# Half of the second layer's weighted sum as three fp16 products, and the adjacency brought in as bf16 by GpSimd's queue

## The chip, the cores and the metric

The kernel runs on one core of one Trainium2 chip. The metric is the device time of one execution in microseconds (us); where several executions are given, the median stands.

## The reference

Two graph-attention layers stand one after the other, each with a residual and a layer norm. There are N = 4096 nodes with 128 features; the adjacency is a 4096 x 4096 int32 matrix.

```python
x = layernorm(x + layer0(x, W, a, adj))
x = layernorm(x + layer1(x, ks, adj))

def layer0(x, W, a, adj):
    h = x @ W
    e = leaky_relu((h @ a[:128])[:, None] + (h @ a[128:])[None, :], 0.2)
    valid = (adj > 0) & (h.sum(1) != 0)[None, :]
    att = softmax(where(valid, e, -1e9), axis=1), zero where not valid
    L = valid.sum(1)
    attention = where(att >= 1e-4, att, 0) * L[:, None], rows with max <= 1e-4 zero
    return elu(h + attention @ h)

def layer1(q, ks, adj):
    s = leaky_relu(q @ ks.T, 0.2)
    return softmax(where(adj > 0, s, -9e15), axis=1) @ ks
```

## The kernel before

The rows are cut into 32 tiles of 128 rows. One tile's attention row block is 128 x 4096; it is made, masked, raised to exponentials, transposed on TensorE in 32 blocks of 128 x 128, copied from PSUM to SBUF, and then multiplied block by block with h (layer 0) or ks (layer 1). Every engine has its own hand-written list of work; engines meet only through counting semaphores (`wait_ge`), and each engine works strictly down its list.

All lists are made of slots. In slot t the engines work on layer 0 of tile t and on layer 1 of tile u = t - 1, and VectorE finishes tile w = t - 2. Work is cut into four chunks of 1024 columns (c = 0..3), and PSUM holds three such chunks at a time (`work`, slots 0 to 2). The lists of one slot are, in order:

- TensorE: `score(u, 3)`; `turn0(t, 0..3)` (transposes of layer 0's exponentials, L211); `sum0(t, 0..3)` (L307); `turn1(u, 0..3)` (transposes of layer 1's exponentials, L211); `sum1(u, 0)`, `sum1(u, 1)` (L326); `turn_q(t)` (L332); `sum1(u, 2)`, `sum1(u, 3)`; `score(t, 0..2)` (fp16 products of q and ks, L286 to L291).
- ScalarE: `bend1(u, 2..3)` (leaky relu of the scores out of PSUM, L400); `copy0(t, 0..3)`; `raise1`, `raise0` (exponentials); `copy1(u, 0)`, `copy1(u, 1)` (layer 1's transposed exponentials from PSUM to `att1T`, L412); `elu_exp(t)`; `copy1(u, 2)`; `raise0(t+1, 1)`; `q_high_part(t)` (L422); `copy1(u, 3)`; `bend0(t+2)` (L380); `bend1(t, 0..1)`.
- VectorE: `mask1(u, 0..3)` (L570); `offset1(u)` (L576); `build_mask(t+2)` (L477); `finish1(w)` (L582 to L593); `coefficient(t)`; `mask0(t+2)` (L483, L488); `residual0(t)` (L537, L540); `elu(t)` (L547 to L554); `normalise0(t)` (L561); `offset0(t+2)`; `threshold0(t+1)`; `q_low_part(t)` (L566); `cut(t+1, 0..1)` (L516); `normalise1(w)`.
- GpSimd: `deviation1(w)`, `deviation0(t)`, the two reciprocal roots of the layer norms.
- SP's queue: the next tile's adjacency (`adj_sb`, 2 MB as int32), the next x tile, and the output.

Before slot 0 stands a prologue: x is loaded in four chunks, transposed, multiplied with W; then d, s, kT (ks transposed as an fp16 pair high and low) and h are made, and tiles 0 and 1 are masked.

Every matrix product in fp32 is two instructions on TensorE, so the 32 blocks of a tile's sum are 64 matmuls in the trace; a transpose is one. The buffer that takes the loaded adjacency also takes the masked product of L483 in its first half (`mask_and_zero`), so a tile's adjacency can be loaded only after L488 of the tile before (`masked0`).

Of the kernel before, what the change touches and what calls it, by code (L numbers as in the profile page):

```python
# [1 line left out]

# [25 lines left out]
def graph_layers(nc, x, adj, W, a, ks, out):  # L28
# [14 lines left out]
    with ExitStack() as ctx:  # L43
        def sb(name, shape, dt=F32):
            return ctx.enter_context(nc.sbuf_tensor(name, shape, dt))
# [7 lines left out]
        def sem2(name):  # L53
            return [sem(name + "_even"), sem(name + "_odd")]

        adj_sb = sb("adj_sb", [P, N], I32)
        mask = [sb(f"mask{i}", [P, N], BF16) for i in range(MASKS)]
        att0 = pair("att0_", [P, N])
        att1 = sb("att1", [P, N])
# [4 lines left out]
        k_all = sb("k_all", [P, BLOCKS, D])  # L64
        kT = sb("kT", [P, 2, N], F16)
        zero_cols = sb("zero_cols", [P, N], BF16)

        mask_and_zero = adj_sb[:, 0:HALF].bitcast(BF16)


        x_all = att0[1][:, :].rearrange("p (b d) -> p b d", d=D)
        xT = att1
        hT = att0T

        ident = sb("ident", [P, P])
# [33 lines left out]
        rstd0 = pair("rstd0", [P, 1])  # L109
        x1 = pair("x1", [P, D])  # L110
        qT = sb("qT", [P, 2, P], F16)
        res1 = pair("res1", [P, D])
        stat1 = pair("stat1", [P, 6])
        mv1 = pair("mv1", [P, 2])
# [7 lines left out]
        acc0 = bank6[:, 0:D]  # L122
        qT_ps = bank6[:, D:2 * D]
        s_ps = bank6[:, 2 * D:2 * D + TILES]
        acc1 = bank7[:, 0:D]


        xall_in = [sem(f"xall_in{c}") for c in range(CHUNKS)]
# [42 lines left out]
        @block.sync  # L171
        def _(sp):
            x_blocks = x.rearrange("(b p) d -> p b d", p=P)
            for c in range(CHUNKS):
                part = slice(c * PER, (c + 1) * PER)
                sp.dma_start(x_all[:, part, :], x_blocks[:, part, :]).then_inc(xall_in[c], 16)
                if c == 0:
                    sp.dma_start(w_sb[:, :], W).then_inc(small_in, 16)
                    for i in range(2):
                        sp.dma_start(a_sb[:, i:i + 1], a[i * D:(i + 1) * D, :]).then_inc(small_in, 16)  # L180
            sp.dma_start(adj_sb[:, :], adj_rows[0]).then_inc(adj_in, 16)
            sp.dma_start(k_all[:, :, :], ks.rearrange("(b p) d -> p b d", p=P)).then_inc(kall_in, 16)
            sp.dma_start(x_sb[0][:, :], x_rows[0]).then_inc(x_in[0], 16)
            sp.dma_start(x_sb[1][:, :], x_rows[1]).then_inc(x_in[1], 16)
            sp.wait_ge(masked0, 1)
            sp.dma_start(adj_sb[:, :], adj_rows[1]).then_inc(adj_in, 16)
            sp.wait_ge(masked0, 2)
            sp.dma_start(adj_sb[:, :], adj_rows[2]).then_inc(adj_in, 16)

            def slot(t):  # L190
                if t + 3 < TILES:
                    sp.wait_ge(masked0, t + 3)
                    sp.dma_start(adj_sb[:, :], adj_rows[t + 3]).then_inc(adj_in, 16)
# [12 lines left out]

        @block.tensor
        def _(pe):
# [42 lines left out]
                make_d(c)  # L251
            pe.wait_ge(s_ready, 1)
            make_s(range(2, TILES))
            pe.wait_ge(kall_in, 16)
            for c in range(CHUNKS):
                if c < 3:
                    pe.wait_ge(d_ready, c + 6)
                    pe.wait_ge(zero_found, c + 6)
                else:
                    pe.wait_ge(kT_low, 1)  # L260
                turn(K_AT + c, c, lambda b: k_all[:, b, :]).then_inc(k_turned, 1)
            for c in range(CHUNKS):
                if c < 3:
                    pe.wait_ge(kT_low, c + 2)
# [8 lines left out]
            def score(t, c):  # L273
                if c == 0:
                    pe.wait_ge(q_high, t + 1)
                    pe.wait_ge(q_low, t + 1)
                if c == 3:
                    pe.wait_ge(bent1, 4 * t + 1)
                elif t > 0:
# [12 lines left out]
                mm.then_inc(scored, 1)  # L292
# [18 lines left out]
            def turn1(u, c, layer0):  # L311
                pe.wait_ge(exp1, 2 * u + 1 + c // 2)
                if c == 3:
                    pe.wait_ge(copied1, 4 * u + 1)
                elif layer0:
                    pe.wait_ge(copied0, 4 * (u + 1) + c + 2)
                else:
                    pe.wait_ge(bent1, 4 * u + 4)
                turn((2, 0, 1, 2)[c], c, lambda b: att1[:, b * P:(b + 1) * P]).then_inc(turned1, 1)

            def sum1(u, c):
                pe.wait_ge(copied1, 4 * u + c + 1)
                if c == 0 and u > 0:
                    pe.wait_ge(res1_ready, u)
                for k in range(c * PER, (c + 1) * PER):
                    mm = pe.matmul(acc1, att1T[:, k * P:(k + 1) * P], k_all[:, k, :], start=(k == 0),  # L326
                                   stop=(k == BLOCKS - 1))
                mm.then_inc(summed1, 1)

            def turn_q(t):  # L330
# [30 lines left out]
        def _(act):  # L361
# [46 lines left out]
            def copy1(u, c):  # L408
                act.wait_ge(turned1, 4 * u + c + 1)
                if u > 0:  # L410
                    act.wait_ge(summed1, 4 * (u - 1) + c + 1)
                nc.scalar.copy(att1T[:, cols(c)], work[:, (2, 0, 1, 2)[c], :]).then_inc(copied1, 1)  # L412

            def elu_exp(t):
                act.wait_ge(y_neg_ready, t + 1)
# [56 lines left out]
        def _(dve):  # L472
# [100 lines left out]

            def offset1(u):
                dve.wait_ge(masked1, 4 * u + 4)
                nc.vector.tensor_reduce(bias1[u % 2][:, :], top1[u % 2][:, :], AX.X, ALU.max,  # L576
                                        negate=True).then_inc(bias1_ready, 1)

            def finish1(w):
                p = w % 2  # L580
# [7 lines left out]
                nc.vector.scalar_tensor_tensor(res1[p][:, :], acc1, rz1[p][:, :], x1[p][:, :], ALU.mult,  # L588
                                               ALU.add).then_inc(res1_ready, 1)
# [42 lines left out]
            def slot(t):  # L632
# [33 lines left out]
        def _(pool):  # L666
# [45 lines left out]
```

## Time and profile before

| What | Value |
|---|---|
| time, median of 3 runs | 949.72 us (949.38 to 950.56) |
| the profiled execution: its time | 949.38 us |
| the profiled execution: its span, first to last instruction | 947.6 us |
| TensorE matmul busy | 907.8 us, 96% of the span |
| ScalarE busy | 779.9 us, 82% |
| VectorE busy | 753.2 us, 79% |
| chain that ended last | TensorE 92% |

The profiled execution's time is 1.8 us more than its span. Busy shares are means over a prologue of some 95 us, 31 equal slots, and a tail; what a change is worth is read from one slot.

### The profile page before, as it was taken

The page shows a single profiled execution, that of the slowest core. Times are in us where ns is not written, and L with a number is a line of the kernel's source. Part 1 is how long each engine was busy: PE and PEld are TensorE (multiplying, and loading weights), DVE is VectorE, ACT ScalarE, POOL GpSimd, SP SyncE. Part 2 cuts the span into 40 slices and gives each one's busy share as a digit, 9 for nine tenths or more (in the row PEclk, how much of TensorE's full clock was granted, in tenths as well). Part 3 has the DMA queues.
Part 4 walks back from the last instruction along what each step waited for, and adds up shares of the span by engine and source line. Part 5 has one row for each costly group of instructions (what it writes and reads, how often), then busy time and mean ns, then how long its engine had stood idle before and what let it go on. Part 6 is the DMA issues. An engine that isn't in the chain of part 4 may idle for free.

```text
span 947.6 us, 17708 instructions
## 1 busy us (share of the span) xinstructions
PE 907.8 (96%) x7152; PEld 802.8 (85%) x7152; DVE 753.2 (79%) x1231; ACT 779.9 (82%) x793; POOL 52.0 (5%) x136
## 2 busy tenths in 40 slices
PE   7954999999999999999999999999999999999996
PEld 4744888888899888888899888888899888888895
DVE  1575888888888898888888898888888898888422
ACT  4345989888898988988898898988898899988754
POOL 0000000000000000000000000000000000000000
PEclk9777999999999999999999999999999999999998
DMA  8204212222222112222222112222222112220000
GB/s 274 68 21 138 93 44 95 95 95 95 96 93 91 48 61 90 95 95 95 96 92 95 56 56 84 95 96 95 95 95 93 67 43 85 95 96 7 4 3 7
DMA packets 19537, 76.70 MB, mean 81 GB/s; under 512 B 1920, under 2 KB 14336, under 8 KB 15360
## 3 DMA queue, kind: packets, MB, share of 16 engines
q1 hardware_dynamic: 19456, 75.57, 22.7%
q8 instruction: 57, 0.93, 0.4%
q14 instruction: 24, 0.20, 0.1%
HBM read 73.47 MB, written 2.10 MB: 80 GB/s over the span
## 4 chain that ended last, share of the span: by engine, by line
PE 92%; DVE 3%; DMA 2%; issue 1%; ACT 1%; SPq 0%; POOL 0%; POOLq 0%; DVEq 0%; ACTq 0%
PE work L211 24%; PE bank L326 24%; PE bank L307 23%; PE work L286 6%; PE work L287 6%; PE work L291 6%; DMA adj_sb<-adj 2%; DVE att L488 1%; PE work L217 1%; PE work L218 1%; PE work L239 1%; DVE adj_sb L483 1%; DMA att<-x 1%; DVE mask L477 0%; ACT att L387 0%
## 5 line engine op out<-in xcount | busy, mean ns | idle before, releaser
L211 PE MATMUL work<-ident,att 128*128 128x128 f32 x2080 | 246.2, 278 | 20.7 <-ACT att0T L394 8.3
L211 PEld LDWEIGHTS work<-ident,att 128*128 128x128 f32 x2080 | 237.1, 143 | 28.4 <-issue 13.9
L326 PE MATMUL bank<-k_all,att1T 128*128 128x128 f32 x2048 | 237.3, 275 | 0.0
L307 PE MATMUL bank<-h_all,att0T 128*128 128x128 f32 x2048 | 235.1, 276 | 0.0
L326 PEld LDWEIGHTS bank<-k_all,att1T 128*128 128x128 f32 x2048 | 233.6, 192 | 0.0
L307 PEld LDWEIGHTS bank<-h_all,att0T 128*128 128x128 f32 x2048 | 232.5, 193 | 0.0
L570 DVE CUSTOM_DVE_ANT_0 att<-att,mask 128x1024 f32<-128x1024 f32 x128 | 156.8, 1225 | 28.0 <-ACT att L400 22.0
L400 ACT ACTIVATE att<-work 128x1024 f32<-128x1024 f32 x128 | 131.1, 1024 | 33.5 <-PE work L291 33.5
L412 ACT COPY att1T<-work 128x1024 f32<-128x1024 f32 x128 | 126.2, 1012 | 30.7 <-PE work L211 30.7
L516 DVE SCALAR_TENSOR_TENSOR att<-att,cut 128x2048 f32<-128x2048 f32 x64 | 147.4, 2345 | 0.0
L488 DVE CUSTOM_DVE_ANT_0 att<-adj_sb,d_all 128x4096 f32<-128x4096 bf16 x32 | 141.6, 4425 | 1.1
L380 ACT ACTIVATE att<-att,s_all 128x4096 f32<-128x4096 f32 x32 | 119.1, 3722 | 14.9 <-DVE top L488 14.9
L405 ACT ACTIVATE att<-att,bias 128x2048 f32<-128x2048 f32 x64 | 130.0, 2033 | 1.5 <-DVE bias L576 1.5
L387 ACT ACTIVATE att<-att,bias 128x2048 f32<-128x2048 f32 x64 | 129.0, 2016 | 0.0
L394 ACT COPY att0T<-work 128x1024 f32<-128x1024 f32 x128 | 120.3, 1036 | 0.3 <-PE work L211 0.3
L286 PE MATMUL work<-kT,qT 128*128 128x512 f16 x256 | 97.8, 382 | 0.7 <-ACT qT L422 0.7
L287 PE MATMUL work<-kT,qT 128*128 128x512 f16 x256 | 97.8, 382 | 0.0
L477 DVE TENSOR_SCALAR mask<-adj_sb 128x4096 bf16<-128x4096 int32 x32 | 73.4, 2294 | 25.5 <-DMA adj_sb<-adj 25.2
L291 PE MATMUL work<-kT,qT 128*128 128x512 f16 x256 | 76.6, 381 | 0.0
L483 DVE TENSOR_TENSOR adj_sb<-mask,zero_cols 128x4096 bf16<-128x4096 bf16 x32 | 73.0, 2283 | 0.0
L291 PEld LDWEIGHTS work<-kT,qT 128*128 128x128 f16 x256 | 25.2, 98 | 30.5 <-issue 0.5
L286 PEld LDWEIGHTS work<-kT,qT 128*128 128x128 f16 x256 | 25.3, 99 | 27.9 <-ACT qT L422 1.0
(69 smaller groups left out, 442.4 us busy)
## 6 DMA issues: line engine op xcount, KB each, us to landing
adj_sb<-adj SPq DMA_DIRECT2D x32, 2048.0 KB, 8.5
att<-x SPq DMA_DIRECT2D x4, 512.0 KB, 5.8
x_sb<-x SPq DMA_DIRECT2D x32, 64.0 KB, 7.4
out<-x SPq DMA_DIRECT2D x32, 64.0 KB, 1.5
w_sb<-W SPq DMA_DIRECT2D x1, 64.0 KB, 3.7
a_sb<-a SPq DMA_DIRECT2D x2, 0.5 KB, 3.6
k_all<-ks SPq DMA_DIRECT2D x1, 0.5 KB, 15.7
```

The source lines that it names most:

```text
L211: mm = pe.transpose(work[:, n % SLOTS, b * P:(b + 1) * P], source(c * PER + b), ident[:, :])
L286: pe.matmul(o, qT[:, 0, :], kT[:, 0, part], start=True, stop=False)
L287: pe.matmul(o, qT[:, 0, :], kT[:, 1, part], start=False, stop=False)
L291: mm = pe.matmul(o, qT[:, 1, :], kT[:, 0, part], start=False, stop=True)
L307: mm = pe.matmul(acc0, att0T[:, k * P:(k + 1) * P], h_all[:, k, :], start=(k == 0), stop=(k == BLOCKS - 1))
L326: mm = pe.matmul(acc1, att1T[:, k * P:(k + 1) * P], k_all[:, k, :], start=(k == 0), stop=(k == BLOCKS - 1))
L387: nc.scalar.activation(b, b, ACT.Exp, bias=bias0[f % 2][:, :], accum_out=z0[f % 2][:, k:k + 1]).then_inc(exp0, 1)
L400: nc.scalar.activation(att1[:, cols(c)], work[:, c % SLOTS, :], ACT.Prelu, alpha=SLOPE).then_inc(bent1, 1)
L405: nc.scalar.activation(att1[:, half(k)], att1[:, half(k)], ACT.Exp, bias=bias1[u % 2][:, :], accum_out=z1[u % 2][:, k:k + 1]).then_inc(exp ...
L488: nc.vector.tensor_tensor_reduce(att0[p][:, :], mask_and_zero, d_all[:, :], 1.0, -NO_ROW_MAX, ALU.add, ALU.max, top0[p][:, :]).then_inc(ma ...
L516: nc.vector.scalar_tensor_tensor(b, b, cut0[p][:, :], b, ALU.is_ge, ALU.mult).then_inc(cut_done, 1)
L570: nc.vector.tensor_tensor_reduce(att1[:, cols(c)], att1[:, cols(c)], mask[u % MASKS][:, cols(c)], 1.0, -3.0e38, ALU.add, ALU.max, top1[u % ...
```

## The change

- `adj_sb` becomes bf16. Its loads leave SP's queue and are issued by GpSimd (`load_adj`), which turns int32 into bf16 on the way. `load_adj(t+3)` stands between `deviation1(t-2)` and `deviation0(t)` on GpSimd's list. The first load is issued at the program's start.
- ks lies in two buffers: blocks 0 to 15 (`k_first`, which shares the memory of `att1T`) and 16 to 31 (`k_rest`). The first 16 blocks are split on VectorE into an fp16 high part and an fp16 remainder, side by side (`k_parts`).
- For chunks 0 and 1, `copy1` writes the transposed exponentials as fp16 (`high1T`), and a new VectorE step `low_part1` subtracts that from PSUM and writes the fp16 remainder (`low1T`). For each of these 16 blocks `sum1` does one fp16 product of 256 columns (high times both parts of ks) and one of 128 columns (remainder times high part), where two fp32 matmuls of 128 columns stood. Chunks 2 and 3 stay as they are.
- The exponentials of layer 1 get a factor of 1024 (`LIFT`), one more small VectorE instruction in `offset1`; `finish1` needs a second multiply-add since the accumulator has two halves.

```diff
-        adj_sb = sb("adj_sb", [P, N], I32)
+        adj_sb = sb("adj_sb", [P, N], BF16)
...
-            sp.dma_start(adj_sb[:, :], adj_rows[0]).then_inc(adj_in, 16)
-            sp.dma_start(k_all[:, :, :], ks.rearrange("(b p) d -> p b d", p=P)).then_inc(kall_in, 16)
+            sp.dma_start(k_first, k_blocks[:, 0:BLOCKS // 2, :]).then_inc(kall_in, 16)
+            sp.dma_start(k_rest[:, :, :], k_blocks[:, BLOCKS // 2:BLOCKS, :]).then_inc(kall_in, 16)
...
             def turn1(u, c, layer0):
                 pe.wait_ge(exp1, 2 * u + 1 + c // 2)
                 if c == 3:
-                    pe.wait_ge(copied1, 4 * u + 1)
+                    pe.wait_ge(low1, 2 * u + 1)
...
+                if c < 2:
+                    pe.wait_ge(low1, 2 * u + c + 1)
                 for k in range(c * PER, (c + 1) * PER):
-                    mm = pe.matmul(acc1, att1T[:, k * P:(k + 1) * P], k_all[:, k, :], start=(k == 0),
-                                   stop=(k == BLOCKS - 1))
+                    if c < 2:
+                        part = slice(k * P, (k + 1) * P)
+                        pe.matmul(acc1, high1T[:, part], k_parts[:, k, :], start=(k == 0), stop=False)
+                        mm = pe.matmul(acc1[:, 0:D], low1T[:, part], k_parts[:, k, 0:D], start=False, stop=False)
...
+            def low_part1(u, c):
+                dve.wait_ge(copied1, 4 * u + c + 1)
+                nc.vector.tensor_tensor(low1T[:, cols(c)], work[:, (2, 0)[c], :], high1T[:, cols(c)],
+                                        ALU.subtract).then_inc(low1, 1)
...
+            nc.vector.tensor_copy(k_parts[:, :, 0:D], k_first).then_inc(k_high, 1)
+            dve.wait_ge(k_high, 1)
+            nc.vector.tensor_tensor(k_parts[:, :, D:2 * D], k_first, k_parts[:, :, 0:D], ALU.subtract).then_inc(k_low, 1)
...
                 if layer0:
                     residual0(t)
+                if layer1:
+                    low_part1(u, 0)
+                if layer0:
                     elu(t)
+                if layer1:
+                    low_part1(u, 1)
+                if layer0:
                     normalise0(t)
...
+            def load_adj(f):
+                if f > 0:
+                    pool.wait_ge(masked0, f)
+                nc.gpsimd.dma_start(adj_sb[:, :], adj_rows[f]).then_inc(adj_in, 16)
+
+            for f in range(3):
+                load_adj(f)
```

On VectorE, from `residual0(t)` to `normalise0(t)` of one slot, this stood before (y and y_neg are residual0, low to mv are elu, x is the normalised tile):

```order
L537 SCALAR_TENSOR_TENSOR y<-bank,coef,h_all 128x128 [waits summed0,coef0_ready]
L540 TENSOR_SCALAR y_neg<-y 128x128 [waits y_ready]
L547 TENSOR_TENSOR low<-y_exp,x_sb 128x128 [waits x_in_even,y_exp_ready]
L549 SCALAR_TENSOR_TENSOR res<-y,low 128x128 [waits low0_ready]
L552 BN_STATS stat<-res 128x6 [waits res0_ready]
L554 BN_AGGR mv<-stat 128x2 [waits stat0_ready]
L561 TENSOR_SCALAR x<-res,mv,rstd 128x128 [waits res1_ready,rstd0_ready]
```

And this stands at the same place now (line numbers of the changed kernel; the two rows that write att1T are `low_part1`):

```order
L556 SCALAR_TENSOR_TENSOR y<-bank,coef,h_all 128x128 [waits summed0,coef0_ready]
L559 TENSOR_SCALAR y_neg<-y 128x128 [waits y_ready]
L604 TENSOR_TENSOR att1T<-work,att1T 128x1024 [waits copied1]
L566 TENSOR_TENSOR low<-y_exp,x_sb 128x128 [waits x_in_even,y_exp_ready]
L568 SCALAR_TENSOR_TENSOR res<-y,low 128x128 [waits low0_ready]
L571 BN_STATS stat<-res 128x6 [waits res0_ready]
L573 BN_AGGR mv<-stat 128x2 [waits stat0_ready]
L604 TENSOR_TENSOR att1T<-work,att1T 128x1024 [waits copied1]
L580 TENSOR_SCALAR x<-res,mv,rstd 128x128 [waits res1_ready,rstd0_ready]
```

The two subtractions stand behind `mask0(t+2)` and `residual0(t)`, one ahead of `elu(t)` and one behind it. On TensorE, the end of `turn1(u, 2..3)` and the start of `sum1(u, 0)` now read:

```order
L216 MATMUL work<-ident,att 128x128 [waits copied0,exp1]
L216 MATMUL work<-ident,att 128x128 x7
L216 MATMUL work<-ident,att 128x128 [waits low1,exp1]
L216 MATMUL work<-ident,att 128x128 x7
L339 MATMUL bank<-k_parts,att1T 128x256 [waits low1,res1_ready,copied1]
L340 MATMUL bank<-k_parts,att1T 128x128
```

`turn1(u, 3)`, `sum1(u, 0)` and, eight pairs later, `sum1(u, 1)` now wait on VectorE's count `low1`; the first two waited on ScalarE's `copied1` before, and everything behind them on TensorE's list waits with them. On GpSimd one slot's list now has the load in the middle:

```order
L734 TENSOR_SCALAR var<-mv 128x1 [waits mv1_ready]
L736 TENSOR_TENSOR rstd<-var,minus_half 128x1 [waits var1_ready]
L718 DMA adj_sb<-adj 128x4096 [waits masked0]
L726 TENSOR_SCALAR var<-mv 128x1 [waits mv0_ready]
L728 TENSOR_TENSOR rstd<-var,minus_half 128x1 [waits var0_ready]
```

The load stands between the two pairs, ahead of the pair that `normalise0(t)` waits for.

## Rows read from the trace of the kernel before

**Rows 1.** The page: busy time by engine; the last chain's shares.
```profile
PE 907.8 (96%) x7152; PEld 802.8 (85%) x7152; DVE 753.2 (79%) x1231; ACT 779.9 (82%) x793; POOL 52.0 (5%) x136
...
PE 92%; DVE 3%; DMA 2%; issue 1%; ACT 1%; SPq 0%; POOL 0%; POOLq 0%; DVEq 0%; ACTq 0%
```

**Rows 2.** The chain in order of time, one slot: start us, us, what.
```profile
420.74 3.49 PE work L211 x32
...
434.87 3.57 PE bank L326 x32
...
438.55 3.57 PE bank L326 x32
442.12 0.21 PE work L286
...
447.31 3.49 PE work L211 x32
```

**Rows 3.** Groups of instructions by line: busy us, mean ns | idle before.
```profile
L477 DVE TENSOR_SCALAR mask<-adj_sb 128x4096 bf16<-128x4096 int32 x32 | 73.4, 2294 | 25.5 <-DMA adj_sb<-adj 25.2 <-issue 0.3
...
L286 PEld LDWEIGHTS work<-kT,qT 128*128 128x128 f16 x256 | 25.3, 99 | 27.9 <-ACT qT L422 1.0 <-issue 0.8
...
L588 DVE SCALAR_TENSOR_TENSOR res<-bank,rz,x 128x128 f32<-128x128 f32 x32 | 11.2, 351 | 12.2 <-PE bank L326 10.7 <-DVE rz L585 0.5
...
L623 DVE TENSOR_TENSOR kT<-work,kT 128x1024 f16<-128x1024 f32 x4 | 4.7, 1218 | 0.8 <-ACT kT L427 0.8
```

**Rows 4.** Timeline of one slot, 471 to 498 us: start, duration, engine, instruction [idle before].
```profile
471.08 1.23 DVE L570 CUSTOM_DVE_ANT_0 att<-att,mask 128x1024 f32<-128x1024 f32 x1 [0.55 <-ACT att L400]
...
476.32 2.29 DVE L477 TENSOR_SCALAR mask<-adj_sb 128x4096 bf16<-128x4096 int32 x1
...
478.52 0.21 DVE L582 TENSOR_SCALAR z_sum<-z 128x1 f32<-128x1 f32 x1
...
485.42 1.93 ACT L412 COPY att1T<-work 128x1024 f32<-128x1024 f32 x2 [0.90 <-PE work L211]
...
487.12 0.33 SPq L193 DMA_DIRECT2D adj_sb<-adj  x1
487.39 0.23 DVE L540 TENSOR_SCALAR y_neg<-y 128x128 f32<-128x128 f32 x1
...
487.99 0.29 DVE L547 TENSOR_TENSOR low<-y_exp,x_sb 128x128 f32<-128x128 f32 x1 [0.38 <-ACT y_exp L416]
...
488.98 0.18 DVE L554 BATCH_NORM_AGGREGATE mv<-stat 128x2 f32<-128x6 f32 x1
...
490.15 0.35 DVE L561 TENSOR_SCALAR x<-res,mv,rstd 128x128 f32<-128x128 f32 x1 [1.00 <-POOL rstd L680]
...
491.42 0.27 PE L332 MATMUL bank<-ident,x 128*128 128x128 f32 x1
...
492.02 0.29 DVE L566 TENSOR_TENSOR qT<-bank,qT 128x128 f16<-128x128 f32 x1 [0.77 <-ACT qT L422]
...
497.65 1.22 DVE L570 CUSTOM_DVE_ANT_0 att<-att,mask 128x1024 f32<-128x1024 f32 x1 [0.56 <-ACT att L400]
```

**Rows 5.** Timeline of the prologue.
```profile
6.09 1.59 SPq L181 DMA_DIRECT2D adj_sb<-adj  x1
...
11.54 1.55 PEld L211 LDWEIGHTS work<-ident,att 128*128 128x128 f32 x8 [0.18 <-DMA att<-x]
...
60.71 0.21 DVE L507 TENSOR_SCALAR cut<-z 128x1 f32<-128x1 f32 x1 [2.75 <-ACT att L387]
...
77.12 1.94 PE L211 MATMUL work<-ident,att 128*128 128x128 f32 x8 [8.35 <-ACT att0T L394]
```

**Rows 6.** The chain in order of time, the prologue.
```profile
41.93 8.15 DMA adj_sb<-adj
```

**Rows 7.** Stretches: length, busy us (count) of PE, PEld, DVE, ACT, POOL; PE clock; DMA share, GB/s.
```profile
75.30:78.70 3.40, 1.58 (x8) 1.61 (x9) 0.00 (x0) 3.40 (x5) 0.00 (x0) 0.50 0.94 390
400.00:426.57 26.57, 26.57 (x220) 23.77 (x219) 23.37 (x40) 23.69 (x25) 1.59 (x4) 1.00 0.24 85
```

More of the change, by code:

```diff
@@ L1 @@
+import math
 from contextlib import ExitStack
@@ L16 @@
 NO_ROW_MAX = 2.0 ** 50
+LIFT = 10.0 * math.log(2.0)
 ROUND = 1.5 * 2.0 ** 23
@@ L63, in graph_layers @@
         h_all = sb("h_all", [P, BLOCKS, D])
-        k_all = sb("k_all", [P, BLOCKS, D])
+        k_rest = sb("k_rest", [P, BLOCKS // 2, D])
+        k_parts = sb("k_parts", [P, BLOCKS // 2, 2 * D], F16)
         kT = sb("kT", [P, 2, N], F16)
+        high1T = att1T[:, 0:HALF // 2].bitcast(F16)
+        low1T = att1T[:, HALF // 2:HALF].bitcast(F16)
         zero_cols = sb("zero_cols", [P, N], BF16)
-        mask_and_zero = adj_sb[:, 0:HALF].bitcast(BF16)
+        mask_and_zero = adj_sb[:, :]
         x_all = att0[1][:, :].rearrange("p (b d) -> p b d", d=D)
         xT = att1
+        k_first = att1T[:, 0:HALF].rearrange("p (b d) -> p b d", d=D)
         hT = att0T
@@ L95, in graph_layers @@
         top1 = pair("top1", [P, CHUNKS])
+        neg1 = pair("neg1", [P, 1])
         bias1 = pair("bias1", [P, 1])
@@ L111, in graph_layers @@
         qT = sb("qT", [P, 2, P], F16)
+        res1_half = pair("res1_half", [P, D])
         res1 = pair("res1", [P, D])
@@ L124, in graph_layers @@
         s_ps = bank6[:, 2 * D:2 * D + TILES]
-        acc1 = bank7[:, 0:D]
+        acc1 = bank7[:, 0:2 * D]
         xall_in = [sem(f"xall_in{c}") for c in range(CHUNKS)]
@@ L155, in graph_layers @@
         turned1, copied1, summed1 = sem("turned1"), sem("copied1"), sem("summed1")
+        k_high, k_low, neg1_ready, low1, res1_half_ready = (
+            sem("k_high"), sem("k_low"), sem("neg1_ready"), sem("low1"), sem("res1_half_ready"))
         z1_summed, rz1_ready, res1_ready = sem("z1_summed"), sem("rz1_ready"), sem("res1_ready")
@@ L253, in _ @@
             make_s(range(2, TILES))
-            pe.wait_ge(kall_in, 16)
+            pe.wait_ge(kall_in, 32)
             for c in range(CHUNKS):
@@ L260, in _ @@
                     pe.wait_ge(kT_low, 1)
-                turn(K_AT + c, c, lambda b: k_all[:, b, :]).then_inc(k_turned, 1)
+                turn(K_AT + c, c, lambda b: k_first[:, b, :] if b < BLOCKS // 2 else k_rest[:, b - BLOCKS // 2, :]).then_inc(k_turned, 1)
             for c in range(CHUNKS):
@@ L278, in score @@
                     pe.wait_ge(bent1, 4 * t + 1)
+                elif t > 0 and c == 0:
+                    pe.wait_ge(low1, 2 * (t - 1) + 2)
                 elif t > 0:
@@ L324, in sum1 @@
                     pe.wait_ge(res1_ready, u)
+                if c < 2:
+                    if u == 0:
+                        pe.wait_ge(k_low, 1)
+                    pe.wait_ge(low1, 2 * u + c + 1)
                 for k in range(c * PER, (c + 1) * PER):
-                    mm = pe.matmul(acc1, att1T[:, k * P:(k + 1) * P], k_all[:, k, :], start=(k == 0),
-                                   stop=(k == BLOCKS - 1))
+                    if c < 2:
+                        part = slice(k * P, (k + 1) * P)
+                        pe.matmul(acc1, high1T[:, part], k_parts[:, k, :], start=(k == 0), stop=False)
+                        mm = pe.matmul(acc1[:, 0:D], low1T[:, part], k_parts[:, k, 0:D], start=False, stop=False)
+                    else:
+                        mm = pe.matmul(acc1[:, 0:D], att1T[:, k * P:(k + 1) * P], k_rest[:, k - BLOCKS // 2, :],
+                                       start=False, stop=(k == BLOCKS - 1))
                 mm.then_inc(summed1, 1)
@@ L411, in copy1 @@
                     act.wait_ge(summed1, 4 * (u - 1) + c + 1)
-                nc.scalar.copy(att1T[:, cols(c)], work[:, (2, 0, 1, 2)[c], :]).then_inc(copied1, 1)
+                else:
+                    act.wait_ge(k_low, 1)
+                to = high1T[:, cols(c)] if c < 2 else att1T[:, cols(c)]
+                nc.scalar.copy(to, work[:, (2, 0, 1, 2)[c], :]).then_inc(copied1, 1)
             def elu_exp(t):
@@ L575, in offset1 @@
                 dve.wait_ge(masked1, 4 * u + 4)
-                nc.vector.tensor_reduce(bias1[u % 2][:, :], top1[u % 2][:, :], AX.X, ALU.max,
-                                        negate=True).then_inc(bias1_ready, 1)
+                nc.vector.tensor_reduce(neg1[u % 2][:, :], top1[u % 2][:, :], AX.X, ALU.max,
+                                        negate=True).then_inc(neg1_ready, 1)
+                dve.wait_ge(neg1_ready, u + 1)
+                nc.vector.tensor_scalar(bias1[u % 2][:, :], neg1[u % 2][:, :], LIFT, None,
+                                        ALU.add).then_inc(bias1_ready, 1)
+            def low_part1(u, c):
+                dve.wait_ge(copied1, 4 * u + c + 1)
+                nc.vector.tensor_tensor(low1T[:, cols(c)], work[:, (2, 0)[c], :], high1T[:, cols(c)],
+                                        ALU.subtract).then_inc(low1, 1)
             def finish1(w):
@@ L587, in finish1 @@
                 dve.wait_ge(summed1, 4 * w + 4)
-                nc.vector.scalar_tensor_tensor(res1[p][:, :], acc1, rz1[p][:, :], x1[p][:, :], ALU.mult,
-                                               ALU.add).then_inc(res1_ready, 1)
+                nc.vector.scalar_tensor_tensor(res1_half[p][:, :], acc1[:, 0:D], rz1[p][:, :], x1[p][:, :], ALU.mult,
+                                               ALU.add).then_inc(res1_half_ready, 1)
+                dve.wait_ge(res1_half_ready, w + 1)
+                nc.vector.scalar_tensor_tensor(res1[p][:, :], acc1[:, D:2 * D], rz1[p][:, :], res1_half[p][:, :],
+                                               ALU.mult, ALU.add).then_inc(res1_ready, 1)
                 dve.wait_ge(res1_ready, w + 1)
@@ L693, in _ @@
                     deviation1(t - 2)
+                if t + 3 < TILES:
+                    load_adj(t + 3)
                 if t < TILES:
```

8 lines of the change are left out of this document (1 added, 7 removed).

## The prediction

> **What bounds the kernel now.** I read the page first, then the chain in order of time, then one slot's timeline. The page gives TensorE 96% busy and 92% of the last chain [rows 1]. In the chain by time a slot of the middle is TensorE without a gap: transposes at 420.74, the next slot's at 447.31, so 26.57 us [rows 2]; the same 26.57 us hold 26.57 us of matmul at a granted clock of 1.00, with VectorE busy 23.37 and ScalarE 23.69 [rows 7]. So TensorE bounds, and VectorE has only some 3 us to spare, in four waits: 0.38 for y_exp, 1.00 for GpSimd's root, 0.77 for q_high, 0.56 for bend1 [rows 4]. Those waits matter here, since the change takes TensorE's work and gives work to VectorE.
>
> **TensorE's part.** Of fp32, 64 instructions for 32 blocks take 2 x 3.57 = 7.14 us [rows 2], 223 ns a block. The 24 fp16 products of 512 columns run from 442.12 to 447.31 [rows 2], 216 ns each, so 256 and 128 columns take 108 and 54 ns if the columns alone set the pace: 162 ns a block. The upper bound is a weight load that a 54 ns product cannot cover: an fp16 load shows 99 ns [rows 3], 108 + 99 = 207. The row is a latency and part of it should overlap, so I take the middle, 185 ns: 1.48 us for a chunk of 8 blocks (1.30 to 1.66). Sixteen blocks then save 16 x 38 = 0.61 us a slot (0.26 to 0.98), and TensorE's own work falls to 25.96 us. The Trainium skill ("TensorE: Matmul & The Clock Gate", section on the back-to-back issue gap) states about 81 ns for each load-and-product pair of 128 columns in a sustained stream, against some 56 ns for a product alone. By it a block would take 108 + 81 = 189 ns and the forecast would be about 977 us; no row of the kernel before has a 128-column fp16 product to judge it by.
>
> **VectorE's part, per slot.** The two subtractions have a row of their own form, fp32 from PSUM less fp16, to fp16, 128 x 1024: 1.22 us [rows 3]; +2.44. The mask step on bf16 instead of int32 has no row. It takes 2.20 us from its start to the next instruction's [rows 4]; bounds are no gain, and half, if two bytes an element double the pace. I take half, -1.10, since input and output then are both 2 bytes wide; the other end is a rival. The factor 1024 is one small instruction, +0.21 (as the 128x1 one at 478.52 [rows 4]); the second multiply-add is +0.35 [rows 3]. Net +1.9: VectorE goes from 23.4 to 25.3 us busy in a slot. That alone would still fit. The order does not let it.
>
> **The loop through the first subtraction.** Count from mask1(u, 0) at 471.08 to the next one at 497.65, 26.57 later [rows 4]. All times below are from that start.
> - y_neg stood at 16.31 (487.39). Ahead of it now lie -1.10, +0.21 and +0.35: 15.8. VectorE has no wait on this stretch to absorb anything.
> - The first subtraction starts at 16.0 and ends at 17.2. Its input is the first of the two copies that ran from 485.42 for 1.93, done near 15.3; the second's, done at 16.27, is there too.
> - turn1(u, 3) now waits for it. Eight transposes at 109 ns (3.49 / 32 [rows 2]) end at 18.1, sum1(u, 0) at 19.6.
> - elu stands behind the subtraction: low at 17.2 instead of 16.91, the aggregate 0.99 later (488.98 less 487.99) at 18.2. The second subtraction runs 18.3 to 19.5, mostly in the 1.00 us that VectorE waited for GpSimd, so it costs VectorE almost nothing; but sum1(u, 1) may not start before 19.5. It starts at 19.6 and ends at 21.08 (20.8 to 21.4).
> - turn_q comes right behind: 21.08 instead of 20.34 (491.42). x is ready at 19.85 (0.35 behind a start near 19.5), so the place in TensorE's list decides, not the norm.
> - From turn_q to the next mask1 took 6.23 us (491.42 to 497.65 [rows 4]): sum1(u, 2..3) in fp32 and the first score, then bend1; ScalarE's bend0 ends within 0.1 us of the same moment. None of it changes. The next mask1 starts at 21.08 + 6.23 = 27.31.
>
> So the slot grows from 26.57 to 27.31, **+0.74 us** (+0.46 to +1.10 by the bounds of a block). TensorE, with 25.96 us of work, now stands idle some 1.35 us a slot, most of it ahead of turn1(u, 3). The saved matmul time is paid back, and more, by a wait for VectorE. Over 31 slots: +22.9 us (+14 to +34).
>
> **The queues.** SP's list loses the adjacency loads; what stays on it (x, out) is not late. GpSimd's list gains one a slot, issued when mask0(t+2) is done (SP's at 487.12 [rows 4]). It must land before the next mask step, at 476.32 + 26.57 = 502.89: 15.8 us for a load that took 8.15 on the chain of the prologue [rows 6]; hidden even at half the rate. deviation0 stands behind it and is wanted at 488.98; that leaves 1.9 us for the issue, and 1 us more before turn_q is touched. SP's issues show 0.33 and, with the queue full, 1.59 us [rows 4, 5], so I cost it at nothing, with the other case a rival.
>
> **The prologue.** The first adjacency load was issued at 6.09, behind all of x [rows 5]; now it starts beside x and shares the transfer engines. All first transposes wait for x; the last eight start at 11.54 [rows 5]. Bounds: nothing, or a whole load, 8.15 us; I take half, +4, since neither queue has a claim to go first. Two later loads (tiles 1 and 2) lie on the chain at 8.15 us [rows 6]; between a saving by half the written bytes and twice the time I take no change, +0.3 each for the issue. Behind them the mask steps are 1.1 shorter. Splitting ks costs VectorE about 1.2 + 2.35 = 3.5 us (half of the mask step's 2.29, twice the subtraction's 1.22 [rows 3]) ahead of threshold0; VectorE idled 2.75 us there until ScalarE was done at 60.71 [rows 5], and the shorter mask step pays the rest. Sum +4 + 0.6 - 1.1 - 0.3, about +3 (-1 to +12). In the tail the shorter sum (-0.6) and the two small instructions (+0.56) cancel.
>
> **Sum.** 949.38 (the profiled execution: span 947.6 and 1.8 around it; 0.3 under the median) + 22.9 + 3 = **975 us**, 2.7% slower. Own range of this case: 962 to 988.
>
> **Rivals.**
> - *Faster: VectorE is in time.* If the first subtraction ended before 16.4 after mask1, the loop would close under 26.5 and TensorE's shorter sum would show. With a block at 185 ns that needs a subtraction of 0.4 us instead of 1.22. For it: only the four rows of L623, all from the prologue, carry the price. Against: same operands, same engine, and VectorE has nothing to skip on the stretch. The time runs from 947 to 949.4 + 3 - 31 x 0.61 = 933, where TensorE bounds: 940.
> - *The mask step keeps its pace on bf16.* Everything from y_neg on is 1.10 later: 27.31 + 1.10, so +34 us and the prologue's 1.1 are lost: 1010. For it: no row shows a one-input step on bf16, so the price I took is only a scaling. Against: int32 in and bf16 out already ran at 4096 elements in 2.29 us, so the step is not at some fixed floor that two narrow sides could not lower.
> - *GpSimd's issue gets in the way.* The load is issued exactly as VectorE runs residual0; if the two hinder each other, or the root comes late, a slot loses 0.3 to 1.6 us by the issues' rows; at 1 us, 1006. The Trainium skill ("SBUF — State Buffer", on who interferes with whom) says GpSimd and VectorE share a port pair that goes whole to whoever comes first, and that a transfer issued by GpSimd starves while VectorE runs its faster copy modes. By it the load would be late too, but 7.6 us of slack take that.
> - *The clock falls in the new gap.* After 8.35 us idle [rows 5] a stretch of 3.4 us was granted 0.50 [rows 7], that is 1.2 GHz. A gap of 1.35 us is far shorter. If it did each slot, 3.4 us at half rate cost 1.7: 975 + 53 = 1028.
> - *No measurable change*, where parts of the first two cases offset: 950.
>
> **Chances.** Forecast 0.62; VectorE in time 0.07; no change 0.05; mask step 0.09; GpSimd 0.12; clock 0.05. About 0.2% is what a measurement of this kernel tells from none. Faster 0.07, same 0.05, slower 0.88. The range 956 to 1006 leaves out the fast cases (0.12) and the upper halves of the slow ones.
>
> **What would show it.** Right: slots of 27.0 to 27.7 us; TensorE idle some 1.3 us ahead of L216's last eight transposes, released by VectorE's L604; L604 near 1.22 us; VectorE's waits for GpSimd and y_exp nearly gone. L496 near 1.15 us, blocks of L339 and L340 near 185 ns, the first transposes of x some 4 us later. Wrong: TensorE without gaps (then blocks and VectorE's stretch to y_neg are shorter than I made them); L496 still at 2.3; L728 late behind L718.

## The result and the profile after

The changed kernel takes 970.45 us (median of 4 runs, 969.15 to 972.46) against 949.55 us (4 runs, 948.36 to 950.56): a ratio of 1.022, with an interval of 1.0203 to 1.0237. It is 2.2% slower. The profiled execution took 970.0 us, its span is 968.2 us, 20.6 us longer than that of before.

| What | before | after |
|---|---|---|
| span of the profiled execution, us | 947.6 | 968.2 |
| one slot, us | 26.57 | 27.10 |
| TensorE busy in it | 26.57 | 25.82 |
| VectorE busy in it | 23.37 | 24.65 |
| ScalarE busy in it | 23.69 | 23.59 |

The page, line of busy times and line of the last chain's shares (they answer to [rows 1]):

```profile
PE 884.1 (91%) x7152; PEld 766.2 (79%) x7152; DVE 804.5 (83%) x1361; ACT 777.6 (80%) x793; POOL 71.7 (7%) x168
...
PE 49%; DVE 36%; issue 9%; ACT 4%; DMA 3%; SPq 0%; POOL 0%; DVEq 0%; POOLq 0%
```

TensorE has 23.7 us less to do and the time is 20.9 us longer. The share of the chain says why: it was TensorE for 92% and is now 49%, with 36% on VectorE (and most of the 9% of issue is VectorE too: the chain counts L507 up to its middle, and what is left of its 4.42 us as issue). The chain in order of time shows where it changes engines in one slot (start us, us, what):

```profile
485.93 0.45 PE work L298 x2
486.39 1.03 ACT att L416
487.45 1.22 DVE att L589
...
488.99 1.23 DVE mask L496
...
492.33 2.29 DVE adj_sb L502
494.65 2.41 DVE att L507
...
499.52 1.23 DVE att1T L604
...
500.89 1.06 PE work L216 x8
...
504.71 3.57 PE bank L342 x32
508.28 0.22 PE work L293
```

Before, such a slot of the chain was TensorE from end to end [rows 2]. Now it leaves TensorE at the last score, goes through the last `bend1` and VectorE's whole list from the last `mask1` to the first subtraction (L604), and comes back to TensorE with the last eight transposes of `turn1(u, 3)`.

The timeline of that slot, in the columns of [rows 4]:

```profile
483.56 1.23 DVE L589 CUSTOM_DVE_ANT_0 att<-att,mask 128x1024 f32<-128x1024 f32 x1 [0.56 <-ACT att L416]
...
488.99 1.23 DVE L496 TENSOR_SCALAR mask<-adj_sb 128x4096 bf16<-128x4096 bf16 x1
...
497.91 1.93 ACT L431 CAST att1T<-work 128x1024 f16<-128x1024 f32 x2 [0.89 <-PE work L216]
...
499.38 0.62 POOL L718 DMA_DIRECT2D adj_sb<-adj  x1 [6.54 <-DVE top L507]
499.38 0.23 DVE L559 TENSOR_SCALAR y_neg<-y 128x128 f32<-128x128 f32 x1
499.52 1.22 DVE L604 TENSOR_TENSOR att1T<-work,att1T 128x1024 f16<-128x1024 f32 x1
...
500.66 0.28 DVE L566 TENSOR_TENSOR low<-y_exp,x_sb 128x128 f32<-128x128 f32 x1
...
500.89 1.06 PE L216 MATMUL work<-ident,att 128*128 128x128 f32 x8 [1.27 <-DVE att1T L604]
...
501.73 1.19 DVE L604 TENSOR_TENSOR att1T<-work,att1T 128x1024 f16<-128x1024 f32 x1
501.79 0.27 PE L339 MATMUL bank<-k_parts,att1T 128*128 128x256 f16 x1
...
501.90 0.22 PE L340 MATMUL bank<-k_parts,att1T 128*128 128x128 f16 x1
...
501.95 0.27 PE L339 MATMUL bank<-k_parts,att1T 128*128 128x256 f16 x1
...
502.84 0.34 DVE L580 TENSOR_SCALAR x<-res,mv,rstd 128x128 f32<-128x128 f32 x1
...
504.43 0.28 PE L348 MATMUL bank<-ident,x 128*128 128x128 f32 x1
...
510.67 1.22 DVE L589 CUSTOM_DVE_ANT_0 att<-att,mask 128x1024 f32<-128x1024 f32 x1 [0.56 <-ACT att L416]
```

The reader is to see one row above all: `500.89 ... x8 [1.27 <-DVE att1T L604]`. TensorE waits 1.27 us for the first subtraction, which could not start earlier since VectorE had only just come to it (499.52; the one copy that it needs, the first of the two that begin at 497.91, was done near 498.9). Then from 501.79 to 501.95 a block of one 256-column and one 128-column product takes 165 ns (109 and 56); the sixteen end at 504.43, 16 times 165 ns later. And the whole list, from one `mask1` (483.56) to the next (510.67), is 27.11 us.

VectorE's lateness is not all of that wait. In the last two slots no further adjacency has to be masked, VectorE's list is short, and the subtraction waits for its copy instead (timeline of the last but one):

```profile
905.79 1.22 DVE L604 TENSOR_TENSOR att1T<-work,att1T 128x1024 f16<-128x1024 f32 x1 [1.24 <-ACT att1T L431]
...
907.16 1.06 PE L216 MATMUL work<-ident,att 128*128 128x128 f32 x8 [0.70 <-DVE att1T L604]
```

TensorE still waits 0.70 us, since copy, subtraction and transposes follow one another, and these slots are 26.53 and 26.54 us from one `turn_q` to the next. So of the 1.27 us some 0.57 are VectorE's lateness. By these rows an earlier place on VectorE's list alone would have brought the slot back to that of before, not below it; no run tries it.

Groups of instructions by line (busy us, mean ns | idle before; to be read beside [rows 3]):

```profile
L604 DVE TENSOR_TENSOR att1T<-work,att1T 128x1024 f16<-128x1024 f32 x64 | 77.2, 1206 | 7.2 <-ACT att1T L431 7.0
L340 PEld LDWEIGHTS bank<-k_parts,att1T 128*128 128x128 f16 x512 | 50.1, 98 | 0.4
...
L496 DVE TENSOR_SCALAR mask<-adj_sb 128x4096 bf16<-128x4096 bf16 x32 | 39.3, 1227 | 16.4 <-DMA adj_sb<-adj 16.4
```

The subtraction costs 1.21 us and the mask step 1.23 instead of 2.29. GpSimd's issue takes 0.62 us (499.38 above).

The prologue, in the same columns as [rows 5]:

```profile
1.96 0.76 POOL L718 DMA_DIRECT2D adj_sb<-adj  x1 [0.31 <-POOL minus_half L712]
2.77 8.86 SPq L187 DMA_DIRECT2D att<-x  x3
...
13.54 1.75 PE L216 MATMUL work<-ident,att 128*128 128x128 f32 x7 [6.56 <-DMA att<-x]
...
40.78 2.29 DVE L502 TENSOR_TENSOR adj_sb<-mask,zero_cols 128x4096 bf16<-128x4096 bf16 x1
```

The adjacency leaves at 1.96, beside x. The transposes of the second chunk of x start at 13.54; in the kernel before the last chunk's had started by 11.54 [rows 5]. The first product of a mask (L502) follows at 40.78, where it stood at 35.14 before; the first score at 100.10, where it stood at 94.86. So the prologue is 5.2 us longer. From one `turn_q` to the next, the first slot is 0.2 us longer than before, 27 slots are 0.54 longer each (14.6), one is 0.8 longer, the last two are as long as before, and what stands behind them is 0.1 shorter: 20.6.

### The profile page after: what moved, and what is told of

It reads as the page before. It is cut to its first block, busy times and chain, and to the rows that moved or that the text cites. A ratio compares the mean times of both kernels' runs of the same rounds, so it can differ in the third digit from the quotient of the medians.

```text
span 968.2 us, 17876 instructions
## 1 busy us (share of the span) xinstructions
PE 884.1 (91%) x7152; PEld 766.2 (79%) x7152; DVE 804.5 (83%) x1361; ACT 777.6 (80%) x793; POOL 71.7 (7%) x168
## 3 DMA queue, kind: packets, MB, share of 16 engines
q0 software_dynamic: 4608, 33.56, 19.7%
q1 hardware_dynamic: 14864, 8.46, 3.3%
## 4 chain that ended last, share of the span: by engine, by line
PE 49%; DVE 36%; issue 9%; ACT 4%; DMA 3%; SPq 0%; POOL 0%; DVEq 0%; POOLq 0%
PE bank L342 12%; DVE att L507 8%; DVE adj_sb L502 7%; PE work L216 6%; PE work L293 6%; PE work L298 6%; PE bank L339 6%; PE work L294 6%; DVE att1T L604 4%; DVE mask L496 4%; DVE att L589 4%; ACT att L416 3%; PE bank L340 3%; PE bank L314 2%; DMA adj_sb<-adj 2%
## 5 line engine op out<-in xcount | busy, mean ns | idle before, releaser
L216 PE MATMUL work<-ident,att 128*128 128x128 f32 x2080 | 251.7, 278 | 65.2 <-DVE att1T L604 38.2
L507 DVE CUSTOM_DVE_ANT_0 att<-adj_sb,d_all 128x4096 f32<-128x4096 bf16 x32 | 141.6, 4425 | 1.1
L396 ACT ACTIVATE att<-att,s_all 128x4096 f32<-128x4096 f32 x32 | 119.1, 3721 | 15.5 <-DVE top L507 15.5
L342 PE MATMUL bank<-k_rest,att1T 128*128 128x128 f32 x1024 | 119.6, 275 | 0.0
L342 PEld LDWEIGHTS bank<-k_rest,att1T 128*128 128x128 f32 x1024 | 117.1, 192 | 0.0
L339 PE MATMUL bank<-k_parts,att1T 128*128 128x256 f16 x512 | 87.9, 273 | 0.0
L340 PE MATMUL bank<-k_parts,att1T 128*128 128x128 f16 x512 | 86.2, 219 | 0.0
L431 ACT CAST att1T<-work 128x1024 f16<-128x1024 f32 x64 | 61.7, 1015 | 30.0 <-PE work L216 29.9
L604 DVE TENSOR_TENSOR att1T<-work,att1T 128x1024 f16<-128x1024 f32 x64 | 77.2, 1206 | 7.2 <-ACT att1T L431 7.0
L502 DVE TENSOR_TENSOR adj_sb<-mask,zero_cols 128x4096 bf16<-128x4096 bf16 x32 | 73.0, 2282 | 0.0
## 6 DMA issues: line engine op xcount, KB each, us to landing
att<-x SPq DMA_DIRECT2D x4, 512.0 KB, 10.2
```

The costliest lines, as they stand in the source:

```text
L216: mm = pe.transpose(work[:, n % SLOTS, b * P:(b + 1) * P], source(c * PER + b), ident[:, :])
L339: pe.matmul(acc1, high1T[:, part], k_parts[:, k, :], start=(k == 0), stop=False)
L342: mm = pe.matmul(acc1[:, 0:D], att1T[:, k * P:(k + 1) * P], k_rest[:, k - BLOCKS // 2, :], start=False, stop=(k == BLOCKS - 1))
L502: nc.vector.tensor_tensor(mask_and_zero, mask[f % MASKS][:, :], zero_cols[:, :], ALU.min).then_inc(zero_masked, 1)
L507: nc.vector.tensor_tensor_reduce(att0[p][:, :], mask_and_zero, d_all[:, :], 1.0, -NO_ROW_MAX, ALU.add, ALU.max, top0[p][:, :]).then_inc(ma ...
```

## Experiments

The theory is the prediction's: all of the loss in a slot is TensorE's wait for the first subtraction, set by its place on VectorE's list; TensorE's shorter sum would show without it. The rivals: the new work as such is too much for VectorE; the adjacency's new path costs in each slot; the clock falls in the gap.

**The subtractions left out.** `low_part1` goes, the product with the remainder reads the fp16 high part again, `turn1(u, 3)` waits for the copy, as before the change, and every other wait for the count `low1` goes too. The remainder of the exponentials is thus left out of the sum; all other work stays.

```diff
-                    pe.wait_ge(low1, 2 * u + 1)
+                    pe.wait_ge(copied1, 4 * u + 1)
...
-                        mm = pe.matmul(acc1[:, 0:D], low1T[:, part], k_parts[:, k, 0:D], start=False, stop=False)
+                        mm = pe.matmul(acc1[:, 0:D], high1T[:, part], k_parts[:, k, 0:D], start=False, stop=False)
...
-                    low_part1(u, 0)
...
-                    low_part1(u, 1)
```

> The two subtractions are left out and the product of the remainder reads the high part instead, so the sum of chunks 0 and 1 is not the reference's; TensorE runs the same list of products, and nothing waits for VectorE's count low1. Theory (the saved matmul time is paid back by waits for the first subtraction): the gap of 1.27 us ahead of the last eight transposes goes, slots fall from 27.11 to about 25.7 us (TensorE's own 25.83, or a little less), time about 926 us. Rival (the fp16 pairs, mixed with fp32 in one sum, or the loads from GpSimd's queue make the slot longer): slots stay near 27.1 us, time near 970.

Measured: 927.75 us (926.95 to 928.24; before 950.28), ratio 0.976 (0.9744 to 0.9776). One slot, as a stretch in the columns of [rows 7]:

```profile
400.00:425.64 25.64, 25.64 (x219) 22.65 (x219) 22.61 (x41) 23.59 (x25) 2.23 (x5) 1.00 0.25 47
```

TensorE is busy for the whole 25.64 us. That is the saving that the three products bring: 26.57 - 25.64 = 0.93 us, or 16 blocks of 223 - 165 = 58 ns. It is there, and the subtractions hide it. Whether by their work or by their place is for the next two.

**One more subtraction, ahead of the first.** The same operation on the same shape, of two tensors that lie ready, into a spare tile that nobody reads.

```diff
+            def extra():
+                nc.vector.tensor_tensor(spare[:, :], d_all[:, 0:CHUNK], kT[:, 0, 0:CHUNK], ALU.subtract)
...
                 if layer1:
+                    extra()
                     low_part1(u, 0)
```

> The changed kernel with one more subtraction of 128 x 1024 per slot on VectorE (into a spare tile nobody reads), right ahead of the first subtraction. Theory (the slot is a loop through the first subtraction): all of its 1.13 us shows, slots of 28.2 us, time about 1005 us. Rival (VectorE is only busy, 24.65 of 27.11 us, and has room for 1.13 more; something else sets the slot): time stays within 3 us of 970.

Measured: 1027.44 us (1026.62 to 1028.07), ratio 1.0811 (1.0795 to 1.0827). The direction is the theory's, but 1005 was expected: the size is 22 us more than that. Three slots one after the other, and of the first two the gap and what followed it (stretches; the number ahead of the DMA share is the granted clock):

```profile
423.06:451.30 28.24, 25.83 (x218) 22.64 (x217) 25.81 (x43) 23.60 (x24) 2.23 (x5) 1.00 0.23 42
451.30:481.21 29.91, 27.50 (x218) 23.78 (x217) 25.80 (x44) 23.60 (x24) 2.23 (x5) 0.94 0.22 41
481.21:509.46 28.25, 25.83 (x218) 22.64 (x217) 25.81 (x44) 23.60 (x24) 2.23 (x5) 1.00 0.23 43
...
439.11:441.52 2.41, 0.00 (x1) 0.03 (x1) 2.41 (x3) 2.41 (x4) 0.39 (x1) 1.00 0.73 78
441.52:445.06 3.54, 3.54 (x40) 3.35 (x41) 2.87 (x11) 0.91 (x2) 0.79 (x2) 1.00 0.92 183
467.36:469.77 2.41, 0.00 (x1) 0.03 (x1) 2.41 (x3) 2.41 (x4) 0.39 (x1) 1.00 0.67 68
470.20:473.55 3.35, 3.35 (x23) 2.78 (x22) 2.51 (x9) 0.47 (x2) 0.79 (x2) 0.53 1.00 203
```

The gap has grown from 1.27 to 2.41 us in both slots, by just the 1.14 us that VectorE is later. The first and the third slot are 28.24 us, 1.14 more than in the changed kernel: the theory's part, one for one. The second is 1.67 us longer again, with the same gap in it. In stretches of 1 us from 470 to 474 the granted clock was 0.70, 0.50, 0.50 and 0.59: half rate, that is 1.2 GHz, for some 3.4 us from 470.4 on, which cost 1.7. Over the span, read from one y_neg to the next, 28 slots are some 1.14 us longer than the changed kernel's (31.9 us) and 15 of them show a granted clock of 0.94 and 1.66 us more (24.9); with 1.0 us that the start is longer this makes the 57.9 us by which the span has grown (1026.1 - 968.2). So the rival that I had called the clock in the gap is real in this kernel at a gap of 2.41 us, after some of the gaps; in the changed kernel, at 1.27 us, every slot from the second on shows 1.00.

**The same subtraction, ahead of `q_low_part`.** The same edit, but behind `threshold0`'s small instructions, where VectorE waits for ScalarE.

> The same extra subtraction, but ahead of q_low_part, where VectorE waits 1.12 us for ScalarE. Theory (only work between mask1 and the first subtraction is on the loop): slots stay at 27.1 to 27.2 us, time 970 to 973. Rival (VectorE's total is the bound): as much as the run with the extra one ahead, some 1005.

Measured: 971.17 us (970.09 to 971.84), ratio 1.0218 (1.0203 to 1.0234); the changed kernel's is 1.022. The stretch of one slot, then TensorE's longest wait (us in total, times, longest):

```profile
400.00:427.11 27.11, 25.83 (x219) 22.63 (x218) 25.77 (x44) 23.59 (x25) 2.23 (x5) 1.00 0.24 44
...
PE work L217 <- DVE att1T L605: 38.3, 31, 1.6
```

VectorE is as busy as in the run before (25.77 against 25.81), and the slot is 27.11 as if nothing had been added. The same subtraction costs 57 us in one place (some 32 through the gap, 25 through the clock) and nothing in the other. It is the place, not the load.

**The adjacency alone.** The kernel before, with its adjacency as bf16 through GpSimd's queue and nothing else.

```diff
-        adj_sb = sb("adj_sb", [P, N], I32)
+        adj_sb = sb("adj_sb", [P, N], BF16)
...
-            sp.dma_start(adj_sb[:, :], adj_rows[0]).then_inc(adj_in, 16)
...
+                nc.gpsimd.dma_start(adj_sb[:, :], adj_rows[f]).then_inc(adj_in, 16)
```

> The kernel before with the adjacency part alone: bf16 buffer, loads issued by GpSimd, all sums in fp32. Theory (the loads and the shorter mask step are off the chain in the slots, the loss is in the prologue where the first load shares the transfer engines with x): slots stay at 26.57 us, time 949.5 + 4 to 6 = 954 us. Rival (GpSimd's issue and the traffic on its queue cost time in every slot): 0.3 us or more a slot, 959 us or more.

Measured: 955.07 us (953.17 to 956.28), ratio 1.0048 (1.0033 to 1.0063). One slot, and two rows of the prologue's timeline:

```profile
400.00:426.57 26.57, 26.57 (x219) 23.77 (x218) 22.11 (x39) 23.60 (x25) 2.22 (x5) 1.00 0.25 46
...
13.33 2.93 PE L203 MATMUL work<-ident,att 128*128 128x128 f32 x12 [6.23 <-DMA att<-x]
...
40.61 2.29 DVE L475 TENSOR_TENSOR adj_sb<-mask,zero_cols 128x4096 bf16<-128x4096 bf16 x1
```

A slot is 26.57 us, as before. VectorE's shorter mask step gains nothing where TensorE bounds, and GpSimd's issue harms nobody. The loss stands outside the slots of the middle: the first product of a mask comes at 40.61 instead of 35.14, and of the 5.7 us by which the span is longer (953.3 against 947.6) 4.9 are gone by the second `turn_q`.

**x first.** The changed kernel, where GpSimd issues its first load only when x has landed.

```diff
                 if f > 0:
                     pool.wait_ge(masked0, f)
+                else:
+                    for c in range(CHUNKS):
+                        pool.wait_ge(xall_in[c], 16)
```

> The changed kernel with one more wait: GpSimd issues its first adjacency load only when all four chunks of x have landed. Theory (x was late since the adjacency load shared the transfer engines with it): the slots stay at 27.11 us, the transposes of x start again near 8 us and not at 13.5, the first mask step stands some 5 us earlier, and the time falls by 5.2 us to 965 us (963 to 967). Rival (x was late for another cause, or the adjacency, which now starts behind x, is late by as much): 970 us, no change.

Measured: 964.32 us (963.95 to 965.26; before 949.38), ratio 1.0156 (1.0142 to 1.017). The prologue's timeline:

```profile
2.77 3.69 SPq L187 DMA_DIRECT2D att<-x  x3
...
8.36 5.47 PE L216 MATMUL work<-ident,att 128*128 128x128 f32 x24 [1.21 <-DMA att<-x]
...
35.79 2.29 DVE L502 TENSOR_TENSOR adj_sb<-mask,zero_cols 128x4096 bf16<-128x4096 bf16 x1
```

SP's three issues take 3.69 us instead of 8.86, the transposes go on at 8.36, the first mask stands at 35.79. The prologue's loss comes from the adjacency beside x, and it is given back whole but for 0.65 us; the slots stay at 27.12.

**The fp16 half moved to chunks 2 and 3, with and without x first.** `turn1(u, 3)` needs the PSUM slot of chunk 0 only. If chunk 0 is a plain copy, the transposes wait for ScalarE, as before the change. The subtractions now belong to chunks 2 and 3: the first goes behind the elu steps, into the wait for GpSimd's root, the second behind the normalised x; ScalarE copies chunk 3 ahead of `raise0(t+1, 1)`. `sum1` takes chunks 0 and 1 in fp32 first, and the first fp16 block's 256 columns stand as two products of 128.

```diff
                 if c == 3:
-                    pe.wait_ge(low1, 2 * u + 1)
+                    pe.wait_ge(copied1, 4 * u + 1)
...
-                if c < 2:
+                if c >= 2:
...
+                if layer1:
+                    copy1(u, 3)
                 if t + 1 < TILES:
                     raise0(t + 1, 1)
...
-                if layer1:
-                    low_part1(u, 0)
                 if layer0:
                     elu(t)
                 if layer1:
-                    low_part1(u, 1)
+                    low_part1(u, 2)
                 if layer0:
                     normalise0(t)
+                if layer1:
+                    low_part1(u, 3)
```

With x first:

> As e5, and the fp16 half is made of chunks 2 and 3 instead of 0 and 1, so that the transposes of chunk 3 wait for ScalarE's copy of chunk 0 alone, as before the change, and no longer for a subtraction. ScalarE copies chunk 3 ahead of the next tile's second exponentials; VectorE subtracts chunk 2 behind the elu steps (in its wait for GpSimd's root) and chunk 3 behind the normalised x. Theory (the loss is the wait for the first subtraction, the work itself fits): TensorE's gap of 1.27 us ahead of the last eight transposes is gone, turn_q stands 20.3 us after the mask step as before the change, the slot is about 26.05 us (25.65 to 26.2) instead of 27.11, and the prologue is as before the change: 934 us (925 to 942), faster than before. Rival (VectorE or ScalarE simply has too much work in a slot, wherever it stands): the wait comes back at the second subtraction or at turn_q, the slot stays at 26.57 us or more, 950 us or more.

Without:

> As e7 but with GpSimd's first load at the program's start again, as in the changed kernel. Theory (the two losses are separate and add up): e7's slots, and e7's time plus the prologue's 5.2 us, 939 us if e7 is 934. Rival (what delayed x does not matter once the slots are shorter, or the slots of e7 owe something to the later load): the same time as e7, or other slots.

Measured: 921.09 us (920.09 to 921.23), ratio 0.9699 (0.9685 to 0.9712) with x first; 926.89 us (926.03 to 928.23), ratio 0.9763 (0.975 to 0.9777) without. With x first, one slot, then its timeline:

```profile
407.17:432.81 25.64, 25.64 (x220) 22.68 (x219) 24.51 (x44) 23.58 (x25) 2.22 (x5) 1.00 0.26 48
...
406.92 0.34 DVE L637 TENSOR_SCALAR x<-res,mv,rstd 128x128 f32<-128x128 f32 x1
407.17 1.22 DVE L595 CUSTOM_DVE_ANT_0 att<-att,mask 128x1024 f32<-128x1024 f32 x1
...
420.15 3.66 PE L216 MATMUL work<-ident,att 128*128 128x128 f32 x32
...
424.47 1.19 DVE L610 TENSOR_TENSOR att1T<-work,att1T 128x1024 f16<-128x1024 f32 x1
...
427.22 0.27 PE L354 MATMUL bank<-ident,x 128*128 128x128 f32 x1
...
427.82 0.29 DVE L591 TENSOR_TENSOR qT<-bank,qT 128x128 f16<-128x128 f32 x1
```

All 32 transposes run in one piece (420.15), TensorE is busy for all of the 25.64 us, and that is the same slot as with the subtractions left out. So the same subtractions as in the changed kernel, no fewer and no shorter, cost nothing where they stand now. The time is 28.3 us under that of before; 31 times 0.93 is 28.8. I had expected 934, from a slot of 26.05 with `turn_q` 20.3 us after `mask1`. `turn_q` stood at 20.05 (427.22 less 407.17) and `q_low_part` at 20.65 (427.82), and VectorE then came to the next `mask1` just as TensorE gave it. The size was missed, by 0.4 us a slot. The margin is thin: in this kernel `mask1` follows the row ahead of it on VectorE without a wait (406.92, 407.17), where it waited 0.55 before [rows 4]. Without x first the time is 5.8 us more, the prologue's loss again: the two causes add up.

## Why the prediction was right, and where its sizes were off

It said 975 us, slower, by a slot that grows from 26.57 to 27.31 through the wait of `turn1(u, 3)` for the first subtraction. Measured are 970.45 and 27.11, through that wait. By its own stations, from `mask1` at 483.56:

| Step | predicted, us after `mask1` | measured |
|---|---|---|
| y_neg | 15.8 | 15.82 |
| first subtraction starts | 16.0 | 15.96 |
| last eight transposes end, `sum1(u, 0)` starts | 18.1 | 18.23 |
| second subtraction starts | 18.3 | 18.17 |
| `sum1(u, 1)` ends, `turn_q` | 21.08 | 20.87 |
| next `mask1` | 27.31 | 27.11 |
| gap on TensorE | some 1.35 | 1.27 |

- **TensorE's part: mis-sized.** I took 185 ns for a block, between 162 and 207; it is 165, near the lower end. The fp16 weight load still shows 98 ns (L340), and yet the next product starts 56 ns after the one before it. The sixteen blocks are 0.32 us shorter than I made them, which makes `turn_q` 0.21 earlier, since the transposes end some 0.1 later. The Trainium skill ("TensorE: Matmul & The Clock Gate", section on the back-to-back issue gap) gives some 81 ns for such a pair of load and 128-column product in a stream, and 56 ns by its formula for a single one; here the 128-column product took 56 ns, not 81. But every second product had 256 columns, so that a load came every 82.5 ns on the mean; a stream of 128-column products alone no run here shows.
- **VectorE's part: right in its rows, its sum too high.** The subtraction at 1.21 us (taken: 1.22), the mask step at 1.23 in place of 2.29 (taken: 1.10 less; it is 1.07), the second multiply-add at 0.35. The small instruction for the factor is 0.15, not 0.21. In busy time a slot has 1.28 us more (24.65 less 23.37), not 1.9: the two subtractions add 2.04 (24.65 less 22.61 without them), and the adjacency alone takes 1.26 off (23.37 less 22.11). The stations do not rest on that sum.
- **The loop: right, and shown.** Left out, the subtractions give the whole 0.93 us back; 1.14 us more ahead of the first one lengthen the gap by 1.14; the same work elsewhere costs nothing; the same subtractions elsewhere cost nothing either.
- **The queues: right.** GpSimd's issue takes 0.62 us of the 1.9 that I had counted free, x waits for the root 1.0 us in the whole span, and y_neg, which runs in the same moment as the issue, takes its 0.23 us as before [rows 4]. The load lands 8.8 us after its issue (median), against 8.5 before.
- **The prologue: mis-sized.** +5.2 us in place of +3. I had given the sharing with x half a load, 4 us; it costs 5.0 (the two kernels with and without x first: 40.78 and 35.79), and the savings that I set against it did not show in the time: with x first, the first `turn_q` stands at 93.88, against 93.66 before. The split of ks takes 1.22 and 2.29 us, as taken, and threshold0's first instruction no longer waits, but stands at 66.72, where it was 60.71 [rows 5].
- **The sum.** The slots together are 15.5 us longer instead of 22.9, the prologue 5.2 instead of 3, the tail -0.1 instead of 0: 20.6 instead of 25.9. Of the 7.4 us in the slots, most is the block at 165 ns; two of the 31 slots lose nothing, which I had not seen. The slots were priced too high and the prologue too low, and that these misses partly cancel is luck.
- **The rivals.** VectorE in time would not have brought the 940 that I gave it: in the last two slots it is in time, and they take 26.53 us, as long as before. VectorE in time in the other slots, the mask step and GpSimd's issue are out by the rows above. The clock in the gap does not happen at 1.27 us; at 2.41 us it does, at the price that I had given it, 1.7 us.

## What to carry to other kernels

When work goes from the engine that bounds to one with time to spare, do not add up busy shares: follow the new step's place through one turn of the loop, and look for what now waits for it on the bounding engine. Here 2.4 us of work with 3 us of room cost 0.54 us a slot in one place, and gained 0.93 in another, by choosing the chunks whose buffer nobody needs soon. Count also the steps that must follow one another: with VectorE in time, copy and subtraction still kept TensorE waiting 0.70. And a load that is moved to its own queue and to the program's start is not free there: it shares the transfer engines with whatever the start waits for.

## What the runs showed of the hardware

- A stream of one 256-column and one 128-column fp16 product takes 165 ns a pair, near the time of its columns (24 products of 512 columns took 216 ns each [rows 2], so 384 columns 162); the loads of 98 ns do not show.
- With gaps of 2.41 us in every slot, the granted clock fell to 0.50 for some 3.4 us in 15 of 28 slots, in the one looked at closely 0.6 us after TensorE had begun again; with gaps of 1.27 us, every slot from the second on shows 1.00. What tells the gaps of 2.41 us with a fall from those without stays open.
- The adjacency of the prologue, issued beside x, held x up: x took 10.2 us to land (median of four) instead of 5.8 before and 6.2 with x first, and the gap ahead of its second chunk's transposes was 6.56 us instead of 1.21 with x first. The Trainium skill ("DMA: Bandwidth & Descriptors", section on queues, rings and completion order) says that a transfer engine goes round the queues that have work, a whole packet from each. From 3 to 12 us the transfer engines were full in the changed kernel and with x first alike (a share of 1.03 in both), so the delay agrees with engines that both queues share; whether the adjacency's larger packets (33.56 MB in 4608, against 8.46 MB in 14864 on the other queue) give it more than its share, no run here shows.
